# Delta rule: three elementwise passes moved from VectorE to ScalarE, and the last dense layer's bias accumulated by TensorE

## What was changed

- VectorE to ScalarE: the keys scaled by their decay (`kd`, now `decay_keys` in slots 0 and 8), the squares of q and k (now `squares_qk` in slot 5), the scaling of o by its inverse length (`unit_o`, slot 8, now 16 instructions with a scale per head and chunk).
- The sum of those squares (`lengths`) moves from slot 7 to slot 6 on VectorE.
- The last dense layer: a third matmul of one row of ones with the bias row goes into each accumulation; VectorE's `bias` passes are gone, and the gelu reads the bank, in two halves in slot 15 where it was one pass over SBUF in slot 0.
- `last_sum` and `last_norm` move from slots 1 and 2 to slots 9 and 10; the store of their result and GpSimd's power for them move behind the work of the second and first pair of inverses.
- `norm1` gets the second variance from the first with three small operations in place of a second pass of statistics; `norm2` applies scale and gain in one operation.
- The waits and the semaphores' counts follow (`yb` becomes `ge`, `kd` is awaited by the scan).

```diff
@@ -1689,14 +1690,18 @@
             done("xn", 1, row_scale(nc, fz, xn, agg[0], rstd[0], TT))
-            row_spread(nc, Chain(dve, ln_step, b * 2), xn, stats[0], agg[0], var[0], TT, s["ln_var"], hold)
+            link = Chain(dve, ln_step, b * 2)
+            link(tt(var[0][:], rstd[0][:], rstd[0][:], ALU.mult))
+            link(tt(var[0][:], var[0][:], agg[0][:, :, 1], ALU.mult))
+            ts(var[0][:], var[0][:], LN_EPS, None, ALU.add).then_inc(s["ln_var"], 1)
         def norm2(b):
             wait, done = waiter(dve, b)
-            link = Chain(dve, aff_step, b * 2)
+            link = Chain(dve, aff_step, b)
             wait("ln_rstd", 2)
-            link(row_scale(nc, xn, fz, agg[0], rstd[0], TT))
-            link(tt(fz[:], fz[:], token_wide(g1), ALU.mult))
+            for t in range(TT):
+                ins = stt(fz[:, t, :], xn[:, t, :], rstd[0][:, t:t + 1], g1[:], ALU.mult, ALU.mult)
+            link(ins)
@@ -1720,16 +1725,12 @@
-        def lengths(part, b):
-            wait, done = waiter(dve, b)
-            link = Chain(dve, l2_step, b * 2)
-            if part == 0:
-                wait("te", 4)
-                link(tt(sq3, qk3, qk3, ALU.mult))
-            else:
-                link.n = 1
-                link(v.tensor_reduce(ssq[:].rearrange("p (t g) -> p t g", t=TT), sq3, AX_X, ALU.add))
-                done("l2v", 1, ts(ssq[:], ssq[:], 1.0, RMS_EPS, ALU.mult, ALU.add))
+        def lengths(b):
+            wait, done = waiter(dve, b)
+            link = Chain(dve, l2_step, b)
+            wait("qsq", 1)
+            link(v.tensor_reduce(ssq[:].rearrange("p (t g) -> p t g", t=TT), sq3, AX_X, ALU.add))
+            done("l2v", 1, ts(ssq[:], ssq[:], 1.0, RMS_EPS, ALU.mult, ALU.add))
@@ -1798,12 +1803,6 @@
                 done("qd", t + 1, ins)
-            for t in (2 * pair, 2 * pair + 1):
-                i = t % 2
-                if t == 2:
-                    wait("kc", 1)
-                k_of = qk[:, t, 1, :, :] if t < 2 else kc[:, t - 2, :, :]
-                done("kd", t + 1, tt(kd[:, t, :, :], k_of, DT_[i][:, :, P - 1:P].broadcast_to([P, DH, KD]), ALU.mult))
@@ -1853,12 +1852,6 @@
-        def unit_o(b):
-            wait, done = waiter(dve, b)
-            wait("orr", 1)
-            by_head = o[:].rearrange("p t (h d) -> p (t h) d", h=DH)
-            done("og", 1, tt(by_head, by_head, orr[:].unsqueeze(2).broadcast_to([P, G, VD]), ALU.mult))
-
@@ -1874,18 +1867,10 @@
-        def bias(p, b):
-            wait, done = waiter(dve, b)
-            wait("y2", p + 1)
-            if p == 0 and later(b, 0):
-                dve.wait_ge(x3_stored, b * 16)
-            done("yb", p + 1, tt(x3[:, 2 * p:2 * p + 2, :], bank[SIDE][:].rearrange("p (t d) -> p t d", t=2),
-                                 b2_s[:].unsqueeze(1).broadcast_to([P, 2, D]), ALU.add))
-
         def last_sum(b):
...
             link = Chain(dve, last_step, b * 3)
-            wait("ge", 1)
+            wait("ge", 2)
@@ -1900,8 +1885,6 @@
                     lengths_o(b - 1)
-                if slot == 7 and front:
-                    lengths(1, b + 1)
@@ -1911,11 +1894,8 @@
                     scan(1, b)
-                if slot == 15:
-                    if front:
-                        scan(0, b + 1)
-                    if past:
-                        bias(0, b - 1)
+                if slot == 15 and front:
+                    scan(0, b + 1)
@@ -1923,10 +1903,6 @@
                     conv(slot - 1, b + 1)
-                if slot == 1 and end:
-                    last_sum(b - 2)
-                if slot == 2 and end:
-                    last_norm(b - 2)
@@ -1938,9 +1914,11 @@
                 if slot == 6 and front:
-                    lengths(0, b + 1)
-                if slot == 8 and past:
-                    unit_o(b - 1)
+                    lengths(b + 1)
+                if slot == 9 and end:
+                    last_sum(b - 2)
+                if slot == 10 and end:
+                    last_norm(b - 2)
@@ -1965,8 +1943,6 @@
                     values_beta(1, b + 1, w)
-                if slot == 15 and past:
-                    bias(1, b - 1)
@@ -2033,6 +2009,29 @@
+        def decay_keys(pair, b):
+            wait, done = waiter(act, b)
+            for t in (2 * pair, 2 * pair + 1):
+                k_of = qk[:, t, 1, :, :] if t < 2 else kc[:, t - 2, :, :]
+                wait("DT", t + 1)
+                for h in range(DH):
+                    ins = a_op(kd[:, t, h, :], k_of[:, h, :], ACT.Copy, scale=DT_[t % 2][:, h, P - 1:P])
+                done("kd", t + 1, ins)
+
+        def squares_qk(b):
+            _, done = waiter(act, b)
+            done("qsq", 1, a_op(sq[:].rearrange("p t n -> p (t n)"), qk[:].rearrange("p t a h d -> p (t a h d)"), ACT.Square))
+
+        def unit_o(b):
+            wait, done = waiter(act, b)
+            act.wait_ge(gate_step, b * 2 + 2)
+            wait("orr", 1)
+            for h in range(DH):
+                for t in range(TT):
+                    part = o[:, t, h * VD:(h + 1) * VD]
+                    ins = a_op(part, part, ACT.Copy, scale=orr[:, t * DH + h:t * DH + h + 1])
+            done("og", 1, ins)
+
@@ -2084,10 +2083,12 @@
-        def gelu(b):
-            wait, done = waiter(act, b)
-            wait("yb", 2)
-            done("ge", 1, a_op(flat(x3[:]), flat(x3[:]), ACT.Gelu))
+        def gelu(p, b):
+            wait, done = waiter(act, b)
+            wait("y2", p + 1)
+            if p == 0 and later(b, 0):
+                act.wait_ge(x3_stored, b * 16)
+            done("ge", p + 1, a_op(flat(x3[:, 2 * p:2 * p + 2, :]), bank[SIDE][:], ACT.Gelu))
@@ -2095,8 +2096,6 @@
                     restart(pair, b)
-                if slot == 0 and end:
-                    gelu(b - 2)
@@ -2110,13 +2109,13 @@
                     turned_n(0, b - 1)
+                if past and slot == 15:
+                    gelu(0, b - 1)
...
                 if front and 2 <= slot <= NP_ + 1:
-                    if slot == 4 and here:
-                        act.wait_ge(s["kd"], b * TT + 2)
@@ -2126,6 +2125,14 @@
                     squares(0 if slot == 12 else 1, b)
+                if here and slot == 0:
+                    decay_keys(0, b)
+                if past and slot == 8:
+                    unit_o(b - 1)
+                if here and slot == 8:
+                    decay_keys(1, b)
+                if front and slot == 5:
+                    squares_qk(b + 1)
@@ -2331,11 +2338,12 @@
         def dense(p, b):
             wait, _ = waiter(pe, b)
-            wait("yb", 1) if p else wait("h2T", 2)
+            wait("ge", 1) if p else wait("h2T", 2)
...
                 for c in range(DT):
-                    ins = mm(bank[SIDE][:, (t % 2) * D:(t % 2 + 1) * D], h2T[:, c, tokens(t)], w2_s[:, c, :],
-                             start=(c == 0), stop=(c == DT - 1))
+                    mm(bank[SIDE][:, (t % 2) * D:(t % 2 + 1) * D], h2T[:, c, tokens(t)], w2_s[:, c, :],
+                       start=(c == 0), stop=False)
+                ins = mm(bank[SIDE][:, (t % 2) * D:(t % 2 + 1) * D], ones[0:1, :], b2_s[0:1, :], start=False, stop=True)
```

More of the change, by code:

```diff
@@ L1436, in delta_rule @@
         INV, MERGED = TT * (LEVELS - BASE), TT * (LEVELS - 1 - BASE)
-        per = dict(ln_var=2, ln_rstd=2, xn=1, u=1, ss=1, ssv=1, ssr=1, h=1, hT_ps=1, hT=2, pj=NP_, tap=NP_, cv=NP_, si=NP_, tk=NP_,
+        per = dict(ln_var=2, ln_rstd=2, xn=1, u=1, qsq=1, ss=1, ssv=1, ssr=1, h=1, hT_ps=1, hT=2, pj=NP_, tap=NP_, cv=NP_, si=NP_, tk=NP_,
                    te=NP_, ab_ps=1, ab=1, beta=1, abs=2, g_in=1, a=1, am=1, l2v=1, l2r=1, qn=1, kb=1, kc=1, vb=2, bk=6, qkT=6,
@@ L1441, in delta_rule @@
                    op=TT, o=TT, osq=TT, ov=1, orr=1, og=1, oT=DH, oTe=DH, en=2, xe=2, tl_var=2, tl_rstd=2, n2=1, xa=1, n2T=2,
-                   h2T=2, y2=2, yb=2, ge=1, x3=1)
+                   h2T=2, y2=2, ge=2, x3=1)
         s = {n: sem("s_" + n) for n in per}
@@ L1539, in period @@
                         send_blocks(0, b)
[L1540 to L1543, removed]
                     if here:
@@ L1556, in period @@
                         send_blocks(1, b)
+                    if end:
+                        dst = by_row(x3_rows, b - 2)
+                        sp.wait_ge(s["x3"], b - 1)
+                        sp.dma_start(dst, x3[:]).then_inc(x3_stored, 16)
+                    if here:
                         return_blocks(1, b)
@@ L1635, in period @@
                         gather_rows(b + 2)
-                    if end:
-                        power(b - 2, var[1][:], rstd[1][:], "tl_var", 2, "tl_rstd", TT)
                     if here:
@@ L1646, in period @@
                         power(b + 1, ssq[:], ssq[:], "l2v", 1, "l2r", 32)
+                    if end:
+                        power(b - 2, var[1][:], rstd[1][:], "tl_var", 2, "tl_rstd", TT)
                     if here:
@@ L1788, in scan @@
                         wait("aB", t + 1)
```

(10 more changed lines are left out.)

## The computation

```python
h = rmsnorm(layernorm(x, ln1_g, ln1_b), rms_in_w)
q = l2norm(silu(causal_conv(h @ Wq))) * 64 ** -0.5
k = l2norm(silu(causal_conv(h @ Wk)))
v = silu(causal_conv(h @ Wv))
g, beta = -exp(A_log) * softplus(h @ Wa + dt_bias), sigmoid(h @ Wb)
# per token: S = S*exp(g); S += k (x) ((v - k.S) * beta); o = q.S
o = rmsnorm(delta_rule(q, k, v, g, beta), o_norm_w) * silu(h @ Wg)
x = x + o @ Wo
x_out = gelu(layernorm(x, ln2_g, ln2_b) @ W2 + b2) + x
```

## The kernel as it stood

| what | value |
|---|---|
| time, median of 3 | 5113.78 us (5108.97 to 5113.98) |
| the profiled execution: its own time, its span | 5122.76 us, 5121.1 us |
| TensorE busy over the span | 4278.9 us (84%) |
| VectorE busy | 2628.7 us (51%) |
| ScalarE busy | 1842.6 us (36%) |
| GpSimd busy | 1075.5 us (21%) |
| 3400 to 3600 us, 200 us of the delta rule: TensorE, VectorE, ScalarE busy | 157.72, 136.14, 86.97 us |
| granted TensorE clock in that stretch | 0.85 |

### Its profile

The page is one execution under the profiler, slowest core; times in us unless marked ns, Lnnn a source line. Parts: engine busy times, 40 slices in busy tenths (PEclk is TensorE's granted clock), DMA queues, the critical chain, the costliest instruction groups (busy, mean ns, idle before and its releaser), DMA issues. The chain is left out here.

```text
span 5121.1 us, 70178 instructions
## 1 busy us (share of the span) xinstructions
PE 4278.9 (84%) x23232; PEld 3060.4 (60%) x23232; DVE 2628.7 (51%) x5708; ACT 1842.6 (36%) x3588; POOL 1075.5 (21%) x1655
## 2 busy tenths in 40 slices
PE   6878886989999999956787787887788788877999
PEld 3555554756666666634565666665666666665666
DVE  7888885412222222226666766666666666631111
ACT  5656661112212112113444444444444444432222
POOL 0111111011111111122333332332232332210000
PEclk8988887999999999977888888888888888888999
DMA  1110102421111111131111111111111110002111
GB/s 31 39 36 26 38 21 53 137 59 53 52 51 53 45 45 49 53 75 31 34 38 34 34 37 33 29 29 35 37 38 37 34 34 25 17 16 66 57 53 49
DMA packets 211802, 219.55 MB, mean 43 GB/s; under 512 B 97860, under 2 KB 177476, under 8 KB 211524
## 3 DMA queue, kind: packets, MB, share of 16 engines
q1 hardware_dynamic: 186452, 139.56, 9.4%
q0 software_dynamic: 25088, 76.83, 5.3%
HBM read 146.85 MB, written 69.99 MB: 42 GB/s over the span
## 5 line engine op out<-in xcount | busy, mean ns | idle before, releaser
L483 PE MATMUL moe_o<-moe_wout,moe_hT 128*128 128x256 f32 x2560 | 563.0, 381 | 24.7 <-DVE moe_hT L511 24.7
L472 PE MATMUL moe_fc<-moe_xT,moe_win 128*128 128x512 f32 x1280 | 558.0, 594 | 3.0 <-DMA moe_win<-in_moe_w 3.0
L483 PEld LDWEIGHTS moe_o<-moe_wout,moe_hT 128*128 128x128 f32 x2560 | 483.1, 190 | 98.1 <-issue 34.0
L500 ACT ACTIVATE moe_rel<-moe_fc 128x512 f32<-128x512 f32 x320 | 191.1, 597 | 917.5 <-PE moe_fc L472 917.5
L472 PEld LDWEIGHTS moe_fc<-moe_xT,moe_win 128*128 128x128 f32 x1280 | 243.9, 191 | 293.6 <-issue 291.4
L511 DVE TENSOR_TENSOR moe_hT<-moe_rel 128x512 f32<-128x512 f32 x320 | 221.9, 693 | 352.6 <-ACT moe_rel L500 352.6
L2169 PE MATMUL gdr_bank<-gdr_hT,gdr_wqkv 128*128 128x512 f32 x512 | 326.3, 772 | 39.1 <-ACT gdr_qk L2013 36.1
L515 DVE COPY moe_osb<-moe_o 128x512 f32<-128x512 f32 x80 | 51.6, 686 | 573.2 <-PE moe_o L483 573.2
L1718 DVE SCALAR_TENSOR_TENSOR gdr_y<-gdr_bank,gdr_cw,gdr_y 128x511 f32<-128x511 f32 (+2 forms) x384 | 287.4, 749 | 100.4 <-ACT gdr_y L1998 79.9
L1614 POOL TENSOR_TENSOR gdr_rstd<-gdr_var,gdr_mhalf 128x4 f32<-128x4 f32 x64 | 65.3, 1020 | 1147.9 <-DVE gdr_var L89 1147.9
L635 PE MATMUL ffn_fc<-ffn_xT,ffn_win 128*128 128x512 f32 x512 | 224.4, 596 | 2.4 <-DMA ffn_win<-ffn_w 2.4
(11 more groups left out here) (382 smaller groups left out, 8668.6 us busy)
## 6 DMA issues: line engine op xcount, KB each, us to landing
slots_out<-moe_osb POOLq DMA_DIRECT2D x40, 512.0 KB, 3.4
ffn_xin<-mixed_rows SPq DMA_DIRECT2D x17, 512.0 KB
gla_xp<-in_xT_rows SPq DMA_DIRECT2D x16, 512.0 KB, 4.7
gla_xres<-in_x_rows SPq DMA_DIRECT2D x16, 512.0 KB, 4.0
token_rows<-gla_x POOLq DMA_DIRECT2D x16, 512.0 KB, 3.4
rt_W<-in_fc_b SPq DMA_DIRECT2D x32, 256.0 KB, 3.4
rt_W<-in_fc_aT SPq DMA_DIRECT2D x32, 256.0 KB, 3.4
moe_win<-in_moe_w SPq DMA_DIRECT2D x8, 1024.0 KB
```

Source lines behind the costliest of these rows:

```text
L472: ins = nc.tensor.matmul(fc_ps[m % 4][:], win[:, c, m * P:(m + 1) * P], xT[:, c, :], start=(c == 0), stop=(c == DT - 1))
L483: ins = nc.tensor.matmul(o_ps[t // 2][:, t % 2, :], hT[:, k, t * P:(t + 1) * P], wout[:, k, :], start=(k == 0), stop=(k == FT - 1))
L500: nc.scalar.activation(rel[:, m % 4, :], fc_ps[m % 4][:], ACT.Relu).then_inc(relu_done, 1)
```

## Expected

The prediction took TensorE and its waits to set the pace: 2.3 + 0.9 + 1.5 - 1.3 = 3.4 us a block, counted as 3, times 16 blocks, about 48 us off 5113.8, so 5066 us, between 5020 and 5108.

## On the chip

New time over old: 1.0015, so close to no change.

The changed kernel takes 5121.31 us (median of 37 executions, 5116.03 to 5142.8) against 5114.54 us before (38 executions, 5095.46 to 5129.22): a ratio of 1.0015, 95% interval 1.0009 to 1.0022. It was forecast at 5066 us.

A forecast was written before the change was run, and what follows sets the result against it.

The forecast's parts named there:

- TensorE runs most of it, and its waits set the pace.: Per block of about 143 us: VectorE and ScalarE matter only where one of them ends a wait of TensorE.
- The reduction out of slot 7, 2.3 us: Slot 7: the 2.29 us reduction ahead of the last copy of U goes to slot 6, cutting the 3.82 us wait by 2.3.
- The scaling of keys away from ahead of R, 0.9 us: Slot 0: two 0.43 us passes for kd no longer stand ahead of R, taking 0.9 us off a 2.40 us wait.
- The scaling of o on ScalarE, a net gain of 1.5 us: Slots 8 and 9: VectorE's 2.29 us pass becomes 4.8 us on ScalarE; 1.5 us gained from the 5.58 us wait.
- its strongest way to slower: Slot 8: ScalarE's 7.2 us hold up QSe and the last SiLU, 2.5 us a block net, 5154 us; slower: 0.15.
- The gelu between the half levels, a loss of 1.3 us: Slot 15: gelu's 1.28 us table load and 0.6 us of gelu delay the second U, at about 1.3 us.
- VectorE's other savings fall where TensorE doesn't wait for it.: Rest of the block: VectorE's savings outside the three touched waits were given no term in the sum.

The follow-up runs named there:

- the moves alone: The changed kernel with the dense part put back as before (bias on VectorE in slot 15, gelu in slot 0): 5073.43 us, 0.9924 of before.

## Review

### Why the prediction was wrong

The prediction was 5066 us, between 5020 and 5108, faster with a chance of 0.73; measured were 5121.3 us, 0.15% above before and 55 us above the forecast. The main cause: the dense layer's new bias matmuls lie on TensorE, the engine that sets the pace, and the sum had no term for them. Without them, and with everything else as changed, the kernel took 5076.4 us, some 39 us less. Together with the gelu's new place the dense part costs 51 us when it is put alone into the kernel before (5163.5 us), and that is more than the moves to ScalarE give (5073.4 us with the moves alone, a gain of 0.76%). The second cause, some 20 us, is the place of the keys in ScalarE's order. The two were not taken out together.

- **"TensorE runs most of it, and its waits set the pace."** Right, and the sum should have followed from it: it counted waits, and put work added to TensorE at nothing, without a reason. The change adds four accumulations of one row to each block. They lengthen each of the two dense passes from 1.73 to 3.27 us; leaving them out shortened the stretch of slot 15 (from the products that spread the rates to the next chunk product) by 2.98 us a block. The prediction named the gelu there and passed over the matmuls in the same hunk.
- **The reduction out of slot 7, 2.3 us.** Right: the wait for the last copy of U fell from 3.82 to 1.20 us, and the stretch of slots 5 to 8 from 26.86 to 24.75.
- **The scaling of keys away from ahead of R, 0.9 us.** Right: the wait fell from 2.40 to 1.48 us, and in the mean of twelve blocks from 2.63 to 1.53.
- **The scaling of o on ScalarE, a net gain of 1.5 us.** Wrong. The price of the pass was right (16 instructions, 4.78 us against 4.8), and TensorE turned o 1.22 us earlier. But the same step saw that the keys' 2.2 us would stand ahead of the last SiLU and gave them no separate term: TensorE waits for that SiLU next, and 2.17 us of the stretch behind the turned o went there. With the keys in slot 11 the stretch was 3.33 us, as before the change, and the kernel took 5098.0 us, 20 us less. The net of the two stretches is a loss of about 1 us a block and not a gain of 1.5. The prediction had this hold-up as its strongest way to slower, at 2.5 us net a block.
- **The gelu between the half levels, a loss of 1.3 us.** Right: without the bias matmuls the stretch of slot 15 was 11.27 us, 1.43 above the 9.84 of before, and the new wait for ScalarE's second half level was 1.25 to 1.53 us in the blocks read of the changed kernel and of the dense part alone.
- **"VectorE's other savings fall where TensorE doesn't wait for it."** Not run by itself; the stretches of slots 3 to 5, 9 to 12 and 12 to 15 moved by 0.43 us or less each. What it left out is the clock. In slots 0 to 3 the granted clock rose from 0.83 to 0.97 in the mean, which shortened the stretch by 2.18 us with the same matmuls. This hid part of the loss: with slot 15 as short as before (moves alone), the same stretch was at 0.906 and 1.7 us longer than in the changed kernel.

With the matmuls (3.0) and the SiLU's wait (2.2) in the sum, its gain of 2.3 + 0.9 + 1.5 - 1.3 = 3.4 us would have become a loss of 1.8 us a block, and the 2.18 us that slots 0 to 3 got from the clock cover that: a time near that of before, as measured. The moves alone fit the same way, as an estimate: 2.3 + 0.9 + 1.5 less the SiLU's 2.2 is 2.5 us a block, 40 us, and with the moves alone the kernel was 39 us faster than before.

What remains open: how much of a saved microsecond arrives. With the bias matmuls left out, with the keys in slot 11, with the dense part alone and with the moves alone, the stretch that the edit was aimed at moved as expected, to within 0.4 us, while 59 to 81% of it, times 16, showed in the time. With the keys in slot 11 and with the moves alone this shortfall is outside the noise (34 us aimed at and 13 to 26 measured, 70 and 33 to 60); without the bias matmuls (48 and 28 to 50) and with the dense part alone (64 and 40 to 62) it lies at the edge of it. The clock moved against the edit each time: in slots 0 to 3 in three of them, by 0.93 to 1.68 us a block, and in slots 9 to 12 with the keys in slot 11, by 0.43 us.

### What to carry to other kernels

Price every instruction that a change adds to the engine that sets the pace before counting waits that it removes there; an addition folded into TensorE's accumulation doesn't become free by contracting only one row. When work moves to an engine that runs in order, look for the next instruction behind it on which the pacing engine waits, and put work that is needed late behind that one: with the same 2.2 us of keys in slot 11 and not in slot 8 the kernel took 20 us less.

### What the runs showed of the hardware

A matmul that contracts one row was no shorter than one that contracts 128: records of 430 against 416 ns, all with 256 columns moving, and weight loads of 187 against 203 ns. The Trainium skill has it in "TensorE: Matmul & The Clock Gate", section "LDWEIGHTS (loading the stationary operand)", for the loads: their time follows the columns and not the rows contracted. This trace agrees with it, 187 ns for one row.

Where it stood it cost more than another matmul of 128 rows. Ahead of each load that changed between 128 rows and one the loads paused for 0.33 us, in all 104 such changes between 2700 and 4450 us of the changed kernel, while within the eight loads of a pass without the bias the pause was 0.03 us. Twelve records at the 0.216 us from start to start of a pass without bias would make 2.59 us, and the pass took 3.27; so, as an estimate, 0.9 us of the 1.54 added are the four records and 0.7 the four changes. What holds a load back at such a change the profile doesn't show, and an order with fewer changes was not run.

TensorE's clock moved within a block. After the wait of 3.82 us ahead of slot 8 in the kernel before, the stretch from the key products to the chunk product ran at a granted clock of 0.50 to 0.65, near the 1.2 GHz level; after 1.20 us in the changed kernel at 1.00, the 2.4 GHz level, in all twelve blocks. TensorE's busy time in that stretch fell from 4.47 to 2.65 us, but the stretch only from 4.49 to 4.17: a wait of 1.5 us for a SiLU, 0.2 before, stood in it instead. And making TensorE idle less ahead of a stretch, or giving it more matmuls there, went with a higher clock in the stretch behind it: slots 0 to 3 at 0.830 before, 0.885 with the dense part alone, 0.906 with the moves alone, 0.970 with both. So part of what slot 15 gave back came out again behind it: without the bias matmuls slot 15 was 2.98 us shorter and slots 0 to 3, at 0.885, were 1.22 us longer.
